# One tile of each eighth group fetched row by row from SyncE's queue in a graph network on one core

## The edit

In groups 8, 16, ... 152 (19 of the 157) GpSimd leaves out the group's last tile. SyncE fetches its 128 rows in the eight steps before, sixteen in each: one load of sixteen node numbers into registers, without a check of their bounds, then sixteen transfers of one row (128 bytes) each, into a buffer `rows_in` with a ring of four. VectorE copies the finished 128 x 32 tile into the place where the gather would have put it, and the readers wait for that copy too. A table of the node numbers, one tile to a partition, is loaded once before the first sweep. The code has a second queue's part (ScalarE's), which `n_row_queues` = 1 leaves unused.

```diff
@@ -34,6 +34,8 @@
 NCH = 25
 CB = 4
 CN = P * CB
+ROW_PERIOD = 8
+ROWS_A_STEP = 16
 PAD_DST = 1 << 20
 WIN = 128
 EPS = 1e-5
@@ -961,6 +963,13 @@
 
 
 
+        n_row_tiles = (G - 2) // ROW_PERIOD
+        row_idx = sb("row_idx", [n_row_tiles, 2, EDGES], i32)
+        rows_in = sb("rows_in", [EDGES, 2, 4, D])
+        r_ld = [[sem(f"rows_in{q}{k}") for k in range(4)] for q in range(2)]
+        r_cp = [sem(f"rows_copied{q}") for q in range(2)]
+        r_ix = sem("row_indices_in")
+        row_sems = (*r_ld[0], *r_ld[1], *r_cp)
         c_sum = sb("c_sum", [P, 2, CB, D + 2])
         c_agg = sb("c_agg", [P, 2, CB, D])
         c_rz = sb("c_rz", [P, 2, CB, 2 * D])
@@ -976,9 +985,51 @@
         def n_tiles(g):
             return T_REAL - GT * (G - 1) if g == G - 1 else GT
 
-        def gathered(g):
-
-            return 16 * sum(n_tiles(k) for k in range(g % 4, g + 1, 4))
+        def row_tile(g):
+
+            k = g // ROW_PERIOD - 1
+            return k if g % ROW_PERIOD == 0 and 0 <= k < n_row_tiles else None
+
+        def n_row_queues(kind):
+            return 1
+
+        def n_gathers(g, kind):
+
+            return n_tiles(g) - (n_row_queues(kind) if row_tile(g) is not None else 0)
+
+        def gathered(g, kind):
+
+            return 16 * sum(n_gathers(k, kind) for k in range(g % 4, g + 1, 4))
+
+        def gather_rows(eng, q, kind, s, feat_in):
+
+            k, part = divmod(s, ROW_PERIOD)
+            first = ROWS_A_STEP * part
+            if q >= n_row_queues(kind) or k >= n_row_tiles or first >= EDGES:
+                return
+            if part == 0:
+                wait(eng, r_cp[q], k - 3)
+            for e in range(first, min(first + ROWS_A_STEP, EDGES), 16):
+                _, nodes = nc.values_load_multi_w_load_instructions(
+                    row_idx[k:k + 1, q, e:e + 16], engines=(eng.engine,), min_val=0, max_val=N - 1,
+                    skip_runtime_bounds_check_because="the transfer checks its own bounds")
+                for i in range(16):
+                    eng.dma_start(rows_in[e + i:e + i + 1, q, k % 4, :], feat_in[bass.ds(nodes[i], 1), :]
+                                  ).then_inc(r_ld[q][k % 4], 16)
+
+        def rows_to_group(dve, g, kind, t):
+
+            k = row_tile(g)
+            if k is not None:
+                for q in range(n_row_queues(kind)):
+                    dve.wait_ge(r_ld[q][k % 4], 16 * EDGES * (k // 4 + 1))
+                    dve.tensor_copy(t[:, g % 4, GT - 1 - q, 0:D], rows_in[:, q, k % 4, :]).then_inc(r_cp[q], 1)
+
+        def rows_there(eng, g, kind):
+            k = row_tile(g)
+            if k is not None:
+                for q in range(n_row_queues(kind)):
+                    eng.wait_ge(r_cp[q], k + 1)
 
         def in_chunk(t, c):
             return t[:, CB * c:CB * c + CB, :]
@@ -1040,6 +1091,7 @@
                     for s in range(last_step + 1):
                         if s + 1 < G:
                             features(s + 1, (s + 1) % 2)
+                        gather_rows(sp, 0, kind, s, feat_in)
                         if 0 <= s - lag < G:
                             store(s - lag)
                         c = chunk_at(s, -1)
@@ -1070,13 +1122,13 @@
                 def _(pool):
                     for g in range(G):
                         wait(pool, e_s1, g - 3)
-                        for j in range(n_tiles(g)):
+                        for j in range(n_gathers(g, kind)):
                             t = GT * g + j
                             pool.indirect_dma_start(out=xe[:, g % 4, j, 0:D], out_offset=None, in_=feat_in[:, :],
                                                     in_offset=bass.IndirectOffsetOnAxis(ap=src_idx[:, t:t + 1], axis=0)
                                                     ).then_inc(e_ga[g % 4], 16)
                     for r in range(4):
-                        pool.wait_ge(e_ga[r], gathered(G - 4 + (r - G) % 4))
+                        pool.wait_ge(e_ga[r], gathered(G - 4 + (r - G) % 4, kind))
 
                 @block.vector
                 def _(dve):
@@ -1099,7 +1151,9 @@
                         dve.tensor_tensor(onehot[:, b, :].rearrange("p (j w) -> p j w", w=W),
                                           rank_t[:, GT * g:GT * g + GT, None].to_broadcast([128, GT, W]),
                                           ps[7][:, None, 0:W].to_broadcast([128, GT, W]), ALU.is_equal).then_inc(e_oh, 1)
-                        dve.wait_ge(e_ga[r], gathered(g))
+                        rows_to_group(dve, g, kind, xg)
+                        rows_there(dve, g, kind)
+                        dve.wait_ge(e_ga[r], gathered(g, kind))
                         for j in range(nt):
                             t = GT * g + j
                             wait(dve, e_pt, t - 3)
@@ -1117,6 +1171,7 @@
                     def messages(g):
                         b, r, nt = g % 2, g % 4, n_tiles(g)
                         wait(dve, e_s1, g - 1)
+                        rows_to_group(dve, g, kind, xe)
                         if kind == 0:
                             dve.tensor_copy(xe[:, r, :, D:D + 1].rearrange("p j o -> p (j o)"),
                                             w_t[:, GT * g:GT * g + GT])
@@ -1265,7 +1321,8 @@
                             pe.matmul(ps[t % 3][:, 0:D * W], lhsT=ehg[:, b, KF * j:KF * j + KF], rhs=xm[:, t % 4, :],
                                       start=True, stop=True).then_inc(e_pt, 1)
                         wait(pe, e_sx, g)
-                        pe.wait_ge(e_ga[r], gathered(g))
+                        rows_there(pe, g, kind)
+                        pe.wait_ge(e_ga[r], gathered(g, kind))
                         for j in range(0, nt, 4):
                             k = min(4, GT - j)
                             last = pe.matmul(ps[4][0:D * k, W * j:W * (j + k)],
@@ -1493,6 +1551,7 @@
                                 outer_out(s)
                             if kind == 2:
                                 edges_to_psum(s)
+                        gather_rows(act, 1, kind, s, feat_in)
                         if kind == 1 and 0 <= s - 1 < G:
                             g = s - 1
                             act.wait_ge(e_cq, g + 1)
@@ -1513,7 +1572,7 @@
                     if kind == 0:
                         for b in range(2):
                             act.wait_ge(e_hs[b], 16 * len(range(b, G, 2)))
-            close((*edge_sems, *chunk_sems), e_ga)
+            close((*edge_sems, *chunk_sems, *row_sems), e_ga)
 
         def store_whole(sp, table, n):
             sp.wait_ge(m_st, n)
@@ -1556,6 +1615,13 @@
                                  ).then_inc(m_ra, 16)
                     sp.dma_start(srow[0:G - 128, 1, :], slotnode0[0:1, 128 * SL:G * SL].rearrange("o (g a) -> (o g) a", a=SL)
                                  ).then_inc(m_ra, 16)
+                    with nc.allow_non_contiguous_dma(reason="one transposed index table"):
+                        for q in range(2):
+                            first = GT * ROW_PERIOD + GT - 1 - q
+                            sp.dma_start(row_idx[:, q, :],
+                                         src_t.rearrange("p t -> t p")[first:first + GT * ROW_PERIOD * (n_row_tiles - 1) + 1:
+                                                                       GT * ROW_PERIOD, :]).then_inc(r_ix, 16)
+                    sp.wait_ge(r_ix, 32)
                     sp.wait_ge(e_w1, 2)
                     for j in range(2):
                         sp.dma_start(en1_bd[D * j:D * j + D, KF * j:KF * j + KF], en1[:, :]).then_inc(e_w1, 16)
```

## What the kernel has to compute

```python
h = jnp.maximum(_layernorm(x, axis=-1), 0.0)
summed = jax.ops.segment_sum(h[src], dst, num_segments=N)               # layer 0: mean, linear, relu
...
w_e = (relu(e_feat @ en1_w.T + en1_b) @ en2_w.T + en2_b).reshape(-1, D, D)
for _ in range(6):                                                      # layer 1
    msg = jnp.einsum('ei,eio->eo', out[src], w_e)
    agg = jax.ops.segment_sum(msg, dst, num_segments=N) + conv_bias
    h = _gru_cell(jax.nn.relu(agg), h, ...); out = h
...
m = jax.nn.relu(node_feat[src] + edge_feat)                             # layer 2, then segment_sum
...
out = segment_sum(ew[:, None] * input_feature[row_f], col_f, N)         # layer 3
```

## Baseline

| | |
|---|---|
| time, median of 3 | 18109.13 us (18106.76 to 18142.97) |
| the profiled execution's own time, its span | 18106.61 us, 18105.1 us |
| busy share: PE, DVE, ACT, POOL | 74%, 40%, 35%, 73% |
| indirect gathers on POOL | 12504 + 1563 |
| busy of these | 11811.5 + 1475.2 us |
| DMA engines, mean | 60 GB/s |
| PE clock granted, fortieths 2 to 31 and the last nine | 0.8 to 0.9, then 0.5 |

### Its profile

How to read it: one execution, slowest core, us unless ns; L and a number is a source line. 1 busy time by engine, 2 the same in 40 slices (tenths; PEclk the granted TensorE clock), 3 DMA queues, 4 the chain that set the end, 5 groups by cost and what they waited for, 6 DMA issues and landing times. The chain is left out here.

```text
span 18105.1 us, 293742 instructions
## 1 busy us (share of the span) xinstructions
PE 13363.7 (74%) x105838; PEld 9699.6 (54%) x105838; DVE 7286.3 (40%) x14618; ACT 6261.3 (35%) x17806; POOL 13289.3 (73%) x14083
## 2 busy tenths in 40 slices
PE   4777788888888888888888888888888333333333
PEld 4666566565565565655566565556566333333333
DVE  2111255554555455545555455545555222211111
ACT  0111245454454454444455445444455100000000
POOL 5777777776777677767777677767777677777777
PEclk9999999998999899989999899989999555555555
DMA  2333222222222222222222222222222111111111
GB/s 73 83 83 82 75 70 71 68 71 64 71 70 70 65 70 70 70 66 69 70 70 71 64 70 70 69 65 69 70 71 70 33 30 30 30 24 17 16 17 16
DMA packets 926392, 1085.22 MB, mean 60 GB/s; under 512 B 457883, under 2 KB 773734, under 8 KB 924966
## 3 DMA queue, kind: packets, MB, share of 16 engines
q1 hardware_dynamic: 452214, 731.96, 12.9%
q0 software_dynamic: 450144, 231.37, 9.6%
q10 hardware_dynamic: 22608, 102.90, 1.4%
HBM read 919.56 MB, written 145.58 MB: 59 GB/s over the span
## 5 line engine op out<-in xcount | busy, mean ns | idle before, releaser
L1075 POOL DMA_INDIRECT xg<-feat,src_idx x12504 | 11811.5, 945 | 4167.5 <-issue 3870.7
L1265 PE MATMUL bank<-xm,ehg 128*128 128x384 f32 x18756 | 7063.1, 537 | 1498.0 <-DVE xm L1106 1496.9
L1106 DVE SCALAR_TENSOR_TENSOR xm<-bank,rank_t,xg 128x384 f32<-128x384 f32 x9378 | 5425.6, 614 | 3134.6 <-DMA xg<-feat,src_idx 1911.3
L1265 PEld LDWEIGHTS bank<-xm,ehg 128*128 128x128 f32 x18756 | 3856.5, 210 | 4232.9 <-issue 1245.6
L1438 ACT ACTIVATE gb<-bank 128x384 f32<-128x384 f32 x9378 | 4602.3, 492 | 3373.7 <-PE bank L1265 3316.4
L1324 PE MATMUL bank<-xg,gb 128*128 128x32 f32 x6252 | 1390.0, 401 | 2529.0 <-DVE xg L1133 1282.7
L1324 PEld LDWEIGHTS bank<-xg,gb 128*128 128x128 f32 x6252 | 1356.9, 331 | 2576.0 <-issue 2218.7
L1075 POOL DMA_INDIRECT gb<-feat,src_idx x1563 | 1475.2, 944 | 563.9 <-issue 475.7
L1283 PE MATMUL bank<-gb,w 128*32 128x120 f32 x60288 | 1744.7, 268 | 7.8 <-ACT tp L1455 7.8
L1413 ACT ACTIVATE cp<-bank 128x32 f32<-128x32 f32 (+1 forms) x471 | 93.5, 198 | 4488.3 <-PE bank L1331 4473.2
L1446 ACT ACTIVATE sx<-bank 32x36 f32<-32x36 f32 (+1 forms) x3768 | 704.3, 187 | 2536.7 <-PE bank L1294 2503.0
(11 more groups left out here) (176 smaller groups left out, 5453.7 us busy)
## 6 DMA issues: line engine op xcount, KB each, us to landing
ehg<-ehid SPq DMA_DIRECT2D x942, 640.0 KB
xg<-feat,src_idx POOLq DMA_INDIRECT x12504
ehid<-ehg ACTq DMA_DIRECT2D x157, 640.0 KB, 3.0
eft<-in_ef_t SPq DMA_DIRECT2D x157, 160.0 KB, 3.1
ehg<-in_ef_e SPq DMA_DIRECT2D x157, 160.0 KB
gb<-feat,src_idx POOLq DMA_INDIRECT x1563
nodesum<-cp SPq DMA_DIRECT2D x1256, 16.0 KB
feat<-hcur SPq DMA_DIRECT2D x200, 62.5 KB
```

The costliest lines, as they stand in the source:

```text
L1075: pool.indirect_dma_start(out=xe[:, g % 4, j, 0:D], out_offset=None, in_=feat_in[:, :], in_offset=bass.IndirectOffsetOnAxis(ap=src_idx[:, ...
L1106: dve.scalar_tensor_tensor(xm[:, t % 4, :].rearrange("p (i w) -> p i w", w=W), ps[7][:, None, 0:W].to_broadcast([128, D, W]), rank_t[:, t: ...
L1265: pe.matmul(ps[t % 3][:, 0:D * W], lhsT=ehg[:, b, KF * j:KF * j + KF], rhs=xm[:, t % 4, :], start=True, stop=True).then_inc(e_pt, 1)
```

## Measured

The edit saved 0.96% of the run time.

The changed kernel takes 17933.86 us (median of 4 runs, 17930.58 to 17970.5) against 18108.43 us for the kernel before: ratio 0.9904, 95% interval 0.9886 to 0.9921. That is 174.6 us less, 1.0%, and 24 us more than forecast.

The account below looks back on a forecast made before the run. The prediction took GpSimd's gathers to bound the kernel, provided SyncE could carry the rows. 18109 us less 213 for 171 gathers plus 14 for additions gave about 17910 us, range 17860 to 18140.

Parts of the forecast that it names:

- Gathers set the pace: On GpSimd: a gather costs 1.247 us, 0.944 us busy and the rest its own issue time; a group of ten takes 12.5 us.
- SyncE carries the rows: SyncE's queue: sixteen rows at 7 to 8.6 us plus register load of 1 or 2 us fit in 10.0 us of waiting.
- The 0.1 to 0.2 us that the forecast put on a row's address: SyncE's queue: address work of 0.1 to 0.2 us a row, beside an issue of 0.34 us.
- The rival, 0.8 us a row: SyncE's step becomes 14.5 us, 1368 steps lose 2 us each, about 20,900 us; slower was given 0.24.
- The row transfers disturb nothing: GpSimd's path: only the index table and a few semaphores were counted as added, both small; VectorE's copies fall in idle time.
- The index table costs 5 to 15 us: Before the first sweep: a transposed load of 4-byte elements, partly hidden behind VectorE's normalization, estimated at 5 to 15 us.
- A row set that lands a few us late costs nothing, since TensorE works off a backlog faster than gathers come: Rows landing a few us late on SyncE's queue were put at no cost, as TensorE catches up faster than gathers come.
- 213 us off the path: GpSimd: 19 gathers fewer in each of 9 sweeps, 171 in all, at 1.247 us each, save 213 us.

## Review

### Why the prediction was right, and where it was too good

The forecast was 17910 us and the change took 17933.86 us. A sweep is one pass over all edges, nine in all; the six heavy ones are those with a matrix per edge. A gap is the time from a sweep's last gather to the next one's first.

**Gathers set the pace: right, and the main cause of the gain.** GpSimd starts one indirect gather every 1.249 us, 944 ns busy and the rest its own issue time, and hardly waits for anything. With 171 gathers fewer the nine sweeps, from first to last gather, take 17346.8 us instead of 17562.3: 215.5 us less, where the forecast had 171 x 1.247 = 213. With the tiles left out and nothing fetched for them the kernel took 17911.1 us, 197 us less than before; the index table's 8 us and 13.5 us of longer gaps are in that.

**SyncE carries the rows: right.** In a step, the time of one group of ten tiles, SyncE fetches sixteen rows and loads their node numbers into registers. Forecast were 7 to 8.6 us for the rows and 1 or 2 us for the registers, in 10.0 us of room. Measured: 6.65 us in the mean and 1.2 us, and SyncE still waits 2.7 us a step of the heavy sweeps for ScalarE's sums. The 0.1 to 0.2 us that the forecast put on a row's address had no row behind it; the trace shows 0.18 us between two issues, two register instructions in it. The condition was a real one. With every row fetched twice its step became 14.95 us against the gathers' 12.5, and the kernel took 21754 us. The rival, 0.8 us a row, failed on its size: 0.42 us. The Trainium skill (Runtime: NRT & Kernel Launch, section "Instruction fetch mechanics") puts a register load at about 200 ns a register even in bulk. An estimate by that figure is 3.2 us for sixteen. The trace doesn't agree: loaded from SBUF by one instruction they took 1.0 us (median of 1368), 63 ns each, and the measurement decides.

**The row transfers disturb nothing: right, though the first trace seemed to say otherwise.** In the change's first profiled execution the gathers came every 1.2516 us, which looked like contention. With the rows fetched and no tile left out, GpSimd started 802 gathers in 1000 us as before, and the time rose by 19 us, 8 of them the index table. In a second trace of the change itself the pitch was 1.249 us.

**The index table costs 5 to 15 us: right.** It holds the node numbers that SyncE loads, and it took 8.1 us. The forecast's sum had 14 us for it and some semaphores.

**"A row set that lands a few us late costs nothing, since TensorE works off a backlog faster than gathers come": this step failed.** VectorE stood 776 us in all in front of rows that had not landed, at 115 of its 171 copies, and in mid-sweep that is indeed made good: the sweeps, first to last gather, are as short as with early rows (17346.8 against 17348.5 us). It is paid in the gaps between the sweeps, when the gathers are over and the sums and the node update set the end. The eight gaps grew from 367.0 to 399.9 us. With the rows fetched one step earlier VectorE waited 7.1 us, the gaps were 379.7 us, and the kernel took 17913.8 us against 17927.7 us of the change on the same chip: 13.9 us between the medians, more than half of the 24 us by which the forecast missed (the two profiled runs are 19.1 us apart).

Behind the six heavy sweeps late rows cost 20.6 us against early ones, and 5.3 of these are backlog: the sweep's last message product, TensorE's matmul with a tile's messages, ends later after the last gather. The other 15.3 us lie behind it, and they go with TensorE's clock (0.50 is 1.2 GHz, 1.00 is 2.4). From 15 to 30 us after the last gather the granted clock was 0.73 in the mean with late rows and 0.93 with early ones. In 35 gaps of seven traces the part behind the last product took 36.1 to 37.0 us at a clock of 0.64 to 0.66 and 31.7 to 32.9 us at 0.92 to 1.00, in every kernel alike. Other traces of both kernels gave 0.68 and 0.87, so that late rows lower this clock is borne out by two traces of each. By what path isn't shown. In one gap TensorE had been busy 14.25 of 15 us before it with late rows and 13.41 with early ones, but after another sweep with early rows it had been busy all 15 and kept 1.00. And late rows with every tile still gathered by GpSimd left the clock at 0.85, against 0.89 before, and lengthened the gaps by 6.3 us only.

**"213 us off the path": some 13 us too much.** The gaps stay 12.7 us longer than before with the rows early, and 13.5 us longer with no rows fetched at all, so this part comes with leaving tiles out. Part of it is backlog. Behind the six heavy sweeps the last message product ends later after the last gather, by 12.6 us in all with early rows, by 9.1 us in another trace of that kernel, and by 6.5 us with no rows fetched; there 4.1 us more are one gap at a clock of 0.64 instead of 0.93. Why the backlog grows I read thus, and no run separates it: the last shortened group is the fifth from a sweep's end, and a gather less brings the last gather forward but not all of the sums behind it.

The sum as it came out, in the change's second trace: 18105.1 - 215.5 (sweeps) + 8.2 (first gather) + 32.9 (gaps) - 0.7 (end) = 17930.0 us. The 32.9 us of the gaps are the term that the forecast put at nothing. The sweeps and the table came out better than forecast, by 2.5 and 5.8 us, and hide a part of it.

### What to carry to other kernels

Where one engine's issue rate is the limit, work moved from it to an idle queue can pay nearly at the full rate, here 175 of 213 us, as long as the queue's step, issues and register loads counted, stays inside the room that its waits show; count that room before sizing the portion. Have the moved data land before the step that reads it becomes due: a wait off the critical path can be made good in mid-stage and still be paid at the stage's end. And when one profiled execution is longer than the median, look for the row that differs between executions before explaining it by the change.

### What the runs showed of the hardware

- A transfer of one 128-byte row with its address in a register: 0.23 us of issue, one every 0.41 us with two register instructions of 37 and 29 ns; one more with the same register, after 0.33 us, with the one of 29 ns.
- Sixteen registers loaded from SBUF by one instruction: 1.0 us in the median, 0.97 to 2.16 us.
- A load of 2432 elements of 4 bytes, transposed, takes about 7.8 us of SyncE's queue to issue (15.63 us for two).
- On SyncE's queue the packets rose from 452214 to 500856, by 48642. The kernel that loads the table and fetches no rows has 457080, so the rows bring 43776, exactly 2 for each of the 21888 transfers. By their sizes in the trace half are of 128 bytes and half of 4. The Trainium skill (DMA: Bandwidth & Descriptors, section on why a DMA increments its semaphore by 16) says that a hardware-issued transfer uses up to 16 engines, and that only those it uses post to the semaphore from the data's side. Two packets a row, one of data and one of the semaphore, agree with that and speak for a single engine.
- The same 64 matmuls took 1.85 or 3.43 us in the same place behind a sweep, with the rows early or late, at a granted clock of 1.00 and of 0.50.
- The gathers' pitch differed by 0.2% between executions of one kernel, 1.2516 and 1.2491 us; what sets it isn't shown.
